# Rotary keys and queries with tokens on partitions, summed on GpSimd and transposed, in place of features on partitions

**Profiler page.** How to read it: one execution, slowest core, us unless ns; L and a number is a source line. 1 busy time by engine, 2 the same in 40 slices (tenths; PEclk the granted TensorE clock), 3 DMA queues, 4 the chain that set the end, 5 groups by cost and what they waited for, 6 DMA issues and landing times.

```text
span 661.9 us, 21303 instructions
## 1 busy us (share of the span) xinstructions
PE 548.6 (83%) x8936; PEld 428.4 (65%) x8936; DVE 454.6 (69%) x1334; ACT 306.6 (46%) x507; POOL 253.1 (38%) x199
## 2 busy tenths in 40 slices
PE   0979988898799887978988798899977848899991
PEld 0566666667666755775676557656854737899991
DVE  5677757969875796697767768883579665444444
ACT  1455744285376514745753285366332613333330
POOL 6403601451280041514603251273035271677742
PEclk9989989899998997999999899897597576999996
DMA  5000007600000100000001000000000013115314
GB/s 136 1 2 1 2 3 249 229 2 18 1 4 2 35 1 3 3 17 1 3 4 32 3 2 19 1 2 2 2 2 3 15 45 104 43 54 147 117 38 144
DMA packets 17425, 24.71 MB, mean 37 GB/s; under 512 B 2578, under 2 KB 12180, under 8 KB 17268
## 3 DMA queue, kind: packets, MB, share of 16 engines
q1 hardware_dynamic: 14836, 18.17, 8.8%
q0 software_dynamic: 2496, 5.18, 2.3%
HBM read 17.12 MB, written 9.33 MB: 40 GB/s over the span
## 4 chain that ended last, share of the span: by engine, by line
PE 61%; DVE 17%; ACT 9%; issue 6%; POOL 5%; DMA 2%; DVEq 0%; SPq 0%; ACTq 0%; POOLq 0%
PE turn L692 9%; PE score L806 8%; PE score L932 7%; PE small L944 6%; PE score L759 6%; PE small L843 5%; PE turn L769 4%; DVE stats L966 4%; PE turn L771 4%; PE small L738 4%; PE small L879 3%; PE turn L709 3%; POOL dispatched L555 2%; POOL rstd L508 2%; ACT xnT L654 2%
## 5 line engine op out<-in xcount | busy, mean ns | idle before, releaser
L508 POOL TENSOR_TENSOR rstd<-veps,mhalf 128x8 f32<-128x8 f32 x28 | 46.4, 1657 | 245.8 <-DVE veps L1001 245.8
L1098 DVE TENSOR_REDUCE top<-score 128x16 f32<-128x1024 f32 (+1 forms) x48 | 58.5, 1218 | 39.6 <-PE score L806 39.5
L640 ACT ACTIVATE probT<-turn 128x512 f32<-128x512 f32 x96 | 53.1, 595 | 66.4 <-PE turn L692 66.0
L806 PE MATMUL score<-kE,qT 32*32 32x64 f32 (+1 forms) x3072 | 62.1, 258 | 9.1 <-issue 8.6
L806 PEld LDWEIGHTS score<-kE,qT 32*32 32x32 f32 (+1 forms) x3072 | 50.6, 121 | 26.4 <-issue 22.6
L692 PE MATMUL turn<-ident,prob 128*128 128x128 f32 x384 | 60.1, 308 | 7.0 <-ACT prob L634 3.8
L627 ACT ACTIVATE kE<-turn,hmask 128x512 f32<-128x512 f32 x64 | 40.2, 685 | 44.9 <-PE turn L771 44.9
L1100 DVE TENSOR_TENSOR prob<-score,top 128x1024 f32<-128x1024 f32 x48 | 58.8, 1224 | 1.6
L692 PEld LDWEIGHTS turn<-ident,prob 128*128 128x128 f32 x384 | 48.5, 158 | 13.4 <-issue 7.9
L932 PE MATMUL score<-xT,w_now 128*128 128x128 f32 x368 | 50.7, 283 | 4.2 <-issue 2.9
L564 POOL DMA_INDIRECT answers<-y_sb,home x46 | 44.9, 977 | 21.0 <-DVE y_sb L1233 11.3
(11 more groups left out here) (127 smaller groups left out, 1104.0 us busy)
## 6 DMA issues: line engine op xcount, KB each, us to landing
w_all<-in_w SPq DMA_DIRECT2D x2, 2048.0 KB, 20.5
dispatched<-in_slots_init SPq DMA_DIRECT2D x2, 1518.0 KB, 9.6
slots<-dispatched SPq DMA_DIRECT2D x6, 396.0 KB, 4.6
pairs<-answers SPq DMA_DIRECT2D x8, 256.0 KB, 3.6
ws<-in_w_s SPq DMA_DIRECT2D x4, 257.0 KB, 2.7
wt<-in_w_t SPq DMA_DIRECT2D x4, 257.0 KB, 2.6
x_in<-in_x SPq DMA_DIRECT2D x2, 512.0 KB, 4.2
vec<-in_vec_in SPq DMA_DIRECT2D x4, 256.0 KB, 4.0
```

Of the source, the lines that this page charges most:

```text
L508: nc.gpsimd.tensor_tensor(rstd[:, q.nth % 4, :], veps[:, q.nth % 4, :], mhalf[:, :], ALU.pow).then_inc(rstd_ready, 1)
L640: nc.scalar.activation(probT[:, q.nth % 2, 2 * k:2 * k + 2, 2 * h:2 * h + 2, :].rearrange("p k g n -> p k (g n)"), turn[:, u % 2, :].rearr ...
L806: last = nc.tensor.matmul(score[b * n:(b + 1) * n, g, c * 2 * n:(c + 1) * 2 * n], qT[q.half][rows, tok:tok + n], kE[q.half][rows, :, tok:t ...
L1098: nc.vector.tensor_reduce(tops, mine, AX_X, ALU.max).then_inc(top_ready, 1)
```

**Starting point.**

| | before |
|---|---|
| times of three runs, us | 668.95, 672.76, 677.95 (median 672.76) |
| span of the profiled execution, us | 661.9 (its own time was not recorded apart) |
| TensorE busy, us (share of the span) | 548.6 (83%) |
| VectorE busy, us | 454.6 (69%) |
| ScalarE busy, us | 306.6 (46%) |
| GpSimd busy, us | 253.1 (38%) |
| mean granted TensorE clock | 0.917 |
| chain that ended last | PE 61%, DVE 17%, ACT 9%, issue 6%, POOL 5%, DMA 2% |

**Computes.**

```python
def _rotary(x):                       # x: tokens n, features dh = 16 of one head
    ...                               # cos, sin: [n, dh], each frequency repeated for a pair
    x_rot = jnp.stack((-x2, x1), axis=-1).reshape(x.shape)   # x1 = x[0::2], x2 = x[1::2]
    return x * cos + x_rot * sin
def _attention(x, w_qkv, w_out, b_out):
    q, k, v = jnp.split(x @ w_qkv, 3, axis=-1)   # 128 features each, 8 heads of 16
    q = _rotary(q)
    k = _rotary(k)
    attn = softmax(einsum('bhid,bhjd->bhij', q, k) * scale)
    ...
for i in range(4):
    x_s = _attention(layernorm(x by (b t), p), spatial weights)
    x_t = _attention(layernorm((x + x_s) by (b p), t), temporal weights)
    x = layernorm(x_s + x_t) + x
```

**Modification.** Keys and queries are projected together with tokens on partitions: for each chunk of 128 tokens the tokens are the stationary operand and the 256 columns of both weights move. A bank then holds two chunks, each with its queries and keys. VectorE multiplies every bank with the cosine, and, with each pair of features read in reverse order (step -1), with the signed sine. GpSimd adds the two products of every bank in place. "fold" transposes keys and queries of each tile in 128x128 blocks; ScalarE copies the keys twice as before, and now the queries once. The shuffle, GpSimd's sine multiply and the exchange matrix go. The order of the steps on every engine stays.

```diff
-        "fold": (0, 0, 2, 0), ...
+        "fold": (0, 0, 4, 0), ...
...
 GpSimd, project:
-                    for t in range(2):
-                        tile = q.proj // 2 + t
-                        cols = slice(t * BANK, (t + 1) * BANK)
-                        pool.wait_ge(swapped, tile + 1)
-                        z = rope2[:, (2 * tile + 1) % 4, :].rearrange("p (s n) -> p s n", n=length)
-                        nc.gpsimd.tensor_tensor(z, z, table[:, 1, None, :].broadcast_to([P, BANK // length, length]),
-                                                ALU.mult).then_inc(q_sine, 1)
-                        pool.wait_ge(q_sine, tile + 1)
-                        pool.wait_ge(proj_free, tile + 1)
-                        nc.gpsimd.tensor_tensor(qT[q.half][:, cols], rope1[:, (2 * tile + 1) % 4, :], rope2[:, (2 * tile + 1) % 4, :],
+                    for i in range(q.proj, q.proj + 4):
+                        pool.wait_ge(proj_free, i + 1)
+                        nc.gpsimd.tensor_tensor(rope1[:, i % 4, :], rope1[:, i % 4, :], rope2[:, i % 4, :],
                                                 ALU.add).then_inc(rope_sum, 1)
...
 ScalarE, part:
                     for t in range(2):
-                        u = fold.turns + t
+                        u = fold.turns + 2 * t
                         cols = slice(t * BANK, (t + 1) * BANK)
                         act.wait_ge(turn_full, u + 1)
                         for e in range(2):
                             last = nc.scalar.activation(kE[q.half][:, e, cols], turn[:, u % 2, :], ACT.Copy, scale=hmask[:, e:e + 1])
                         last.then_inc(turn_free[u % 2], 1)
+                        u += 1
+                        act.wait_ge(turn_full, u + 1)
+                        nc.scalar.activation(qT[q.half][:, cols], turn[:, u % 2, :], ACT.Copy).then_inc(turn_free[u % 2], 1)
...
 TensorE, project:
-                    for t in range(2):
-                        cols = xnT[:, q.half * HT + t * BANK:q.half * HT + (t + 1) * BANK]
-                        for j, off in enumerate((WK, WQ)):
-                            i = q.proj + 2 * t + j
...
-                            nc.tensor.matmul(score[:, i % 4, :], w[:, off:off + P], cols, start=True,
-                                             stop=True).then_inc(proj_full, 1)
+                    for t in range(4):
+                        i = q.proj + t
...
+                        for c in range(2):
+                            tok = (q.half * HC + 2 * t + c) * P
+                            last = nc.tensor.matmul(score[:, i % 4, c * 2 * P:(c + 1) * 2 * P], xnT[:, tok:tok + P], w[:, WQ:WQ + 2 * P],
+                                                    start=True, stop=True)
+                        last.then_inc(proj_full, 1)
 TensorE, fold:
                     for t in range(2):
-                        tile, u = proj // 2 + t, q.turns + t
-                        if u >= 2:
-                            wait_read(pe, turn_free, u - 2)
-                        pe.wait_ge(rope_done, 2 * tile + 1)
-                        nc.tensor.matmul(turn[:, u % 2, :], ident[:, :], rope1[:, 2 * tile % 4, :], start=True, stop=False)
-                        pe.wait_ge(rope_done, 2 * tile + 2)
-                        nc.tensor.matmul(turn[:, u % 2, :], exch[:, :], rope2[:, 2 * tile % 4, :], start=False,
-                                         stop=True).then_inc(turn_full, 1)
+                        pe.wait_ge(rope_sum, proj + 2 * t + 2)
+                        for j, off in enumerate((WK, WQ)):
+                            turned([rope1[:, (proj + 2 * t + c // 2) % 4, c % 2 * 2 * P + off:c % 2 * 2 * P + off + P]
+                                    for c in range(4)], q.turns + 2 * t + j)
...
 VectorE, project:
-                    for t in range(2):
-                        tile = q.proj // 2 + t
...
-                        times(rope1, 2 * tile, 0).then_inc(rope_done, 1)
-                        times(rope2, 2 * tile, 1).then_inc(rope_done, 1)
...
-                        nc.vector.stream_shuffle(rope2[:, i % 4, :], score[:, i % 4, :], SWAP).then_inc(swapped, 1)
-                        times(rope1, i, 0).then_inc(proj_free, 1)
+                    every = [P, BANK // DH, DH // 2, 2]
+                    cos, sine = (table[:, row, :].rearrange("p (n r) -> p n r", r=2)[:, None, :, :].broadcast_to(every) for row in range(2))
+                    def duos(t):
+                        return t.rearrange("p (s n r) -> p s n r", n=DH // 2, r=2)
+                    for t in range(4):
+                        i = q.proj + t
+                        if i >= 4 and t % 2 == 0:
+                            dve.wait_ge(turn_full, FOLD[i // 4 - 1] + t + 2)
+                        dve.wait_ge(proj_full, i + 1)
+                        mine = duos(score[:, i % 4, :])
+                        nc.vector.tensor_tensor(duos(rope1[:, i % 4, :]), mine, cos, ALU.mult)
+                        nc.vector.tensor_tensor(duos(rope2[:, i % 4, :]), mine[:, :, :, ::-1], sine, ALU.mult).then_inc(proj_free, 1)
```

More of the change, by code:

```diff
@@ L50 @@
 SCALE = DH ** -0.5
-SWAP = [i ^ 1 for i in range(32)]
 WQ, WK, WV, WO, GAMMA, BETA, WCOLS = 0, 128, 256, 384, 512, 513, 514
@@ L202 @@
 USES = {"project": (4, 0, 0, 0), "values": (0, 0, 0, 2), "score": (0, 1, 0, 0), "turn": (0, 0, 2, 0),
-        "fold": (0, 0, 2, 0), "head": (0, 0, 2, 0), "tail": (0, 0, 2, 0), "out": (0, 0, 2, 2), "logits": (0, 0, 0, 1), "place": (0, 0, 0, 1)}
+        "fold": (0, 0, 4, 0), "head": (0, 0, 2, 0), "tail": (0, 0, 2, 0), "out": (0, 0, 2, 2), "logits": (0, 0, 0, 1), "place": (0, 0, 0, 1)}
 def group_of(i):
@@ L254, in fold_units @@
 def fold_units():
-    out = {}
-    for key in STEPS:
-        if key[0] == "fold":
-            for t in range(2):
-                out[STEPS[("project",) + key[1:]].proj // 2 + t] = STEPS[key].turns + t
-    return out
+    return {STEPS[("project",) + key[1:]].proj // 4: STEPS[key].turns for key in STEPS if key[0] == "fold"}
 FOLD = fold_units()
@@ L274, in metaformer @@
 def metaformer(nc, x, w_s, w_t, vec_in, rope_s, rope_t, headmask, ident_in, pairmask,
-               router, centre_in, exch_in, w1, w2, route_const, triangle, slots_init, out):
+               router, centre_in, w1, w2, route_const, triangle, slots_init, out):
     ctx = ExitStack()
@@ L293, in metaformer @@
         rope2 = at("rope2", [P, 4, BANK], 8192)
-        exch = at("exch", [P, P], 19968)
         def halves(name, slot):
@@ L348, in metaformer @@
         b_both = sb("b_both", [P, P])
-        cs_s = sb("cs_s", [P, 2, PATCH])
-        cs_t = sb("cs_t", [P, 2, TIME])
+        cs_s = sb("cs_s", [P, 2, DH])
+        cs_t = sb("cs_t", [P, 2, DH])
         hmask = sb("hmask", [P, 2])
@@ L385, in metaformer @@
         proj_free = sem("proj_free")
-        swapped = sem("swapped")
-        rope_done = sem("rope_done")
         rope_sum = sem("rope_sum")
-        q_sine = sem("q_sine")
         score_full = sem("score_full")
@@ L452, in _ @@
                              (cs_t[:, :, :], rope_t), (hmask[:, :], headmask), (pmask[:, :], pairmask),
-                             (rt[:, :], router), (centre[:, :], centre_in), (exch[:, :], exch_in), (rc[:, :], route_const), (tri[:, :, :], triangle)):
+                             (rt[:, :], router), (centre[:, :], centre_in), (rc[:, :], route_const), (tri[:, :, :], triangle)):
                 sp.dma_start(dst, src).then_inc(loaded, 16)
@@ L510, in _ @@
                 elif q.step == "project":
-                    table, length = (cs_s, PATCH) if q.kind == S else (cs_t, TIME)
-                    pool.wait_ge(loaded, 16 * 11)
-                    for t in range(2):
-                        tile = q.proj // 2 + t
-                        cols = slice(t * BANK, (t + 1) * BANK)
-                        pool.wait_ge(swapped, tile + 1)
-                        z = rope2[:, (2 * tile + 1) % 4, :].rearrange("p (s n) -> p s n", n=length)
-                        nc.gpsimd.tensor_tensor(z, z, table[:, 1, None, :].broadcast_to([P, BANK // length, length]),
-                                                ALU.mult).then_inc(q_sine, 1)
-                        pool.wait_ge(q_sine, tile + 1)
-                        pool.wait_ge(proj_free, tile + 1)
-                        nc.gpsimd.tensor_tensor(qT[q.half][:, cols], rope1[:, (2 * tile + 1) % 4, :], rope2[:, (2 * tile + 1) % 4, :],
+                    for i in range(q.proj, q.proj + 4):
+                        pool.wait_ge(proj_free, i + 1)
+                        nc.gpsimd.tensor_tensor(rope1[:, i % 4, :], rope1[:, i % 4, :], rope2[:, i % 4, :],
                                                 ALU.add).then_inc(rope_sum, 1)
@@ L569, in _ @@
         def _(act):
-            act.wait_ge(loaded, 16 * 11)
+            act.wait_ge(loaded, 16 * 10)
             act.wait_ge(rt_full, 1)
@@ L682, in _ @@
         def _(pe):
-            pe.wait_ge(loaded, 16 * 11)
+            pe.wait_ge(loaded, 16 * 10)
```

(54 more changed lines are left out.)

**After the run.** Run time went up by 2.1%.

| | before | after |
|---|---|---|
| median of the first comparison, us | 672.13 (4 runs, 668.95 to 677.95) | 685.81 (4 runs, 684.36 to 687.41) |
| ratio, 95% interval | 1 | 1.021 (1.015 to 1.027) |
| span of the profiled execution, us | 661.9 | 685.5 |
| its mean granted TensorE clock | 0.917 | 0.904 |

The change makes the kernel slower by about 14 us. Repeated beside the experiments it gave 1.0221 (1.0141 to 1.0302). The executions of one kernel spread by up to 3%, so a ratio counts only those within 1.5% of the fastest of their kernel, while medians and means here take in all of them. The profiled execution of before is one of its shorter ones, so the two traces stand 23.6 us apart, more than the medians do.

A forecast was written before the change was run, and what follows sets the result against it. In the four attention layers TensorE was taken to carry the chain of waits most of the time, other engines close behind around projections. 1.5 + 1.7 - 0.7 = 2.5 us a layer, 10 us over four, gave 682 us, range 667 to 695.

The forecast's parts named there:

- the likeliest case: Whole kernel: a time within 2% of before, chance 0.55, against 0.10 for faster by over 2% and 0.35 for slower.
- TensorE gains by transposes in place of full-width passes, 21 us in all: Folds: one half's keys cost 3.44 us today, sixteen transposes about 2.1; 1.3 us saved in each of 16 folds.
- VectorE's eight multiplies cost what six and two shuffles did: Projections: eight multiplies of 0.64 us, 5.2 us, against 5.3 us for six and two shuffles; no change.
- In the spatial second half the fold is held for the sums, the values follow 2 us later, and 1.5 us are carried: Spatial second half: last fold begins at 314.3, values at about 315.3 instead of 313.15; 1.5 us a layer carried.
- the forecast's 314.3: Spatial second half: time when GpSimd's fourth bank is added and the last fold begins, with VectorE starting at 307.79.
- Behind the spatial first half's projection 1.7 us: Behind that projection: the same wait, plus query copies of 0.6 us beside key copies of 0.64, moves scores 1.7 us back.
- In the temporal second half 0.7 us saved: Temporal second half: sums are ready long before the fold, which alternates with ScalarE's copies; 0.7 us a layer saved.
- 0.5 + 3.9 us against 3.4 + 0.2 + 1.3: Temporal second half: the terms given for the fold alternating with ScalarE's copies, behind the claimed 0.7 us saved.
- the sum: Four attention layers: 1.5 + 1.7 - 0.7 = 2.5 us longer a layer, 10 us over four.
- The strongest way to the other side: the waits hide and TensorE's saving counts, 652 us: Whole kernel: waits hide in other engines' slack, 1.3 us saved in 16 folds counts fully, 21 us: 652; no own chance.

**Why the prediction was right, and where it fell short.**

The forecast was 682 us, 10 us more than before, in a range of 667 to 695, with the likeliest case inside 2%. Measured were 685.8 us, 14 more: right way, a little too small, and at the edge of 2% instead of inside.

**The main cause.** In the changed kernel keys and queries have to pass four additions of GpSimd, 1.27 us each, before TensorE, which goes through its list in order, can fold them, and everything behind the fold waits. With the same additions made beside that path (the fold then takes VectorE's products alone), the ratio fell from 1.022 to 1.010 on the same chip, and what the kernel takes above one of before at the same mean clock from 8.7 to 0.8 us. Much of the loss reaches the time through the clock: behind the waits TensorE drops from 2.4 to 1.2 GHz (granted clock 0.50 over 6.5 us), and the mean over an execution fell from 0.914 to 0.898, worth 7.6 us at 4.75 us for 0.01 (executions of the kernel before lie on that line). With the waits filled with useless multiplications the mean was back at 0.913, the ratio at 1.009, and of the 16.3 us between the means 3.3 were left. The sums aren't all of it: with the additions beside the path the mean clock was still 0.903, and TensorE still stood idle 32.2 us ahead of the transposes (37.5 in the change), 21.4 of them for ScalarE's key copies.

**"TensorE gains by transposes in place of full-width passes, 21 us in all": right as work, nothing of it as time.** The folds went from 66.5 us of passes (33.8 and 32.7) to 42.0 of transposes, but TensorE as a whole was busy only 15 us less (548.6 to 533.5), as other work ran longer at the lower clock: the value matmuls took 43.2 us instead of 36.1. The kernel was 14 us slower. What was left out stood next to waits, and turned into idle time.

**"VectorE's eight multiplies cost what six and two shuffles did": right.** 453.1 us busy after 454.6; a product with the pair read in reverse takes 683 ns, one read forward 685. (Eight at 0.64 us are 5.1, not 5.2.)

**"In the spatial second half the fold is held for the sums, the values follow 2 us later, and 1.5 us are carried": mechanism right, size wrong.** The second pair of units (keys and queries of the second tile) started at 337.09, where the forecast's 314.3 and the traces' offset of 22.9 give 337.2. But the stretch around it, from the first half's residual to the second half's first maximum, grew by 4.1 us a layer (20.0 to 24.1). With the waits kept and filled it was 22.1 us at full clock: the wait is 2.1 us, carried in full and not to three quarters, and the other 2.0 come with 1.2 GHz, at which the value matmuls took 3.64 us instead of 1.99 and eight of the sixteen transposes 1.97 instead of 1.09.

**"Behind the spatial first half's projection 1.7 us": mis-sized both ways.** From the temporal second half's first maximum to the next layer's first, the stretch whose clock was no lower than before grew by 0.6 us (17.5 to 18.1, with 3.8 and 2.0 us at the lower clock), in the two others by 5.1 and 3.9, with 11.0 and 11.7 us at the lower clock against 2.1 and 4.1.

**"In the temporal second half 0.7 us saved": right way, size not settled.** The forecast's own terms, 0.5 + 3.9 us against 3.4 + 0.2 + 1.3, give 0.5. From the spatial second half's residual to the temporal second half's first maximum, the shortest of the four stretches went from 28.8 to 28.1 us, and the mean of four from 30.5 to 30.3; with the waits filled with transposes the four took 28.3, 28.1, 28.1 and 30.2, so more than 0.7 can be saved where the clock holds.

**The step that failed** is the sum: 2.5 us a layer, 10 us, holds a term for each wait and none for what a wait does to TensorE's clock. The waits alone cost 8.7 us by the line of equal mean clock, but only 3.3 and 4.9 with the waits filled (with multiplications and with transposes), so 10 us was near them or too much, and the missing term was 7.6 us or more. That the total came as near as 10 to 14 us owes something to luck.

**"The strongest way to the other side: the waits hide and TensorE's saving counts, 652 us"** didn't happen, and could not: TensorE was the one that waited.

What stays open: how the loss divides over the two spatial halves; how much of the lower clock comes from the waits for ScalarE's copies and from TensorE's having less to do; and what the copies of the queries would cost if nothing waited for the sums. With queries neither transposed nor copied the kernel was as slow as the change (1.020), but at a mean clock of 0.884, where it lies 4.5 us under the line and the change 8.7 above it, so the copies and transposes aren't free; they weren't taken out with the sums off the path.

**What to carry to other kernels.**

Where an engine works through a list in order, a new hop in front of one step is paid by all that stands behind it: look at when that step's operand is ready, not at how much work the step has. Where TensorE's work follows its idle time at once, ask for two prices, as here: the wait (2.1 us a layer in the spatial second half), and what the clock takes from the matmuls behind it (2.0). And expect an experiment that removes an instruction to move its neighbours: keep the instruction and take only its result off the path.

**What the runs showed that was not expected.**

- The mean granted clock explains nearly all of the spread of one unchanged kernel: 660 us at 0.931, 679 us at 0.891, 33 executions, correlation -0.95.
- Taking work out of TensorE and ScalarE left the time as it was (queries neither transposed nor copied: 1.020 beside the change's 1.021), and adding useless work took 1.2% off (1.009). Transposes as filling held the clock in the waits as multiplications did, 22.21 us at 1.00 in both.
- Two additions of GpSimd on SBUF operands, moved beside VectorE's normalisation, turned an instruction of 0.17 us into 2.30 and four of 1.11 us together into 3.21, while the additions took no longer. That kernel was 6% slower than before although GpSimd had 80 us less to do; how much of the 6% this is wasn't measured apart.
- A step of -1 in the innermost dimension of two elements, read from PSUM in float32, cost nothing on VectorE: 683 ns for 128x512 against 685 read forward.
